# Third layer of a recommendation tower weighted on VectorE, the last products packed ahead of a store, and weights loaded behind the first step's chunks

## The chip, the cores and the metric

The kernel runs on one core of a Trainium2 chip. The metric is the device time of one execution in microseconds (us). Engines: PE is TensorE (matrix products and transposes), ACT is ScalarE, DVE is VectorE, POOL is GpSimd, and SP is the engine that issues most DMAs. A name with a q behind it (SPq) is an engine's sequencer, where DMAs are issued.

## What is computed

For 2048 samples there is a dense vector of 128 numbers and 26 ids, each of which picks a row of 128 numbers from its own table (nine of the tables with 1000 rows are handled apart, see below). The 27 vectors of a sample are multiplied with each other, pair by pair, and the 351 products go through three dense layers:

```python
e = jnp.stack([tbl_0[ids[:, 0]], ..., tbl_25[ids[:, 25]]], axis=1)
T = jnp.concatenate([r_dense[:, None, :], e], axis=1)          # 27 vectors
z = jnp.einsum('bnd,bmd->bnm', T, T)[:, iu0, iu1]              # pairs n < m
h = jnp.concatenate([z, r_dense], axis=1)                      # 479 numbers
h = jnp.maximum(h @ W_top1 + b_top1, 0.0)                      # 512
h = jnp.maximum(h @ W_top2 + b_top2, 0.0)                      # 256
y = h @ W_top3                                                 # 1
```

## The kernel before, in words

**Tiling.** The batch is cut into eight steps (k = 0 to 7) of 256 samples, and a step into two tiles of 128. Each engine runs a program of its own, written out by hand, and they meet at semaphores.

**Vectors.** 17 fields are gathered: POOL issues one indirect DMA per field and tile (L416), 272 in all, into a ring of 19 slots of `rows`; a slot comes free when PE has transposed it (L415). PE transposes them in chunks of four, `rows0` for the first tile and `rows1` for the second (L472; the last chunk of a tile is one gather and the dense vector). The other nine fields are looked up by products: their tables lie in SBUF, split into a high and a low part (ACT L573, DVE L684), DVE makes one-hot columns from the ids (L694; eight instructions a field, in two pieces, in a ring of four pieces), and PE multiplies (L454, `onehot` chunks of two fields). Both kinds of chunk go through three PSUM banks `ps_vec` and are copied to `vecs` by ACT (L589), and by DVE for every second `rows1` chunk (L703).

**Pairs.** A pair set is four products of vectors with themselves for 16 samples (L487); there are eight a tile, `pairs0` and `pairs1`, in three banks, copied to `prods` by ACT (even ones, L597) and DVE (odd ones, L710). The first set of a tile waits for all its vectors to be copied (L480, L481). SP writes the products of a step to DRAM with four DMAs and reads them back transposed with nine, `packed` (L290, L296).

**Layers.** The layers of step k - 1 run inside step k: `packed` is rounded to a high and a low part (L605 on ACT, L714 on DVE), first layer in four blocks and second in two on PE, each product as three (L493 to L495), relus on ACT (L621, L622, L627), low parts on DVE (L725). The third layer, `mlp3` (L535), is two products of 256 columns with the two columns of w3 (L540), summed in PSUM; ACT copies y (L631) and SP stores it (L319). `h2` and `y_sb` lie in the buffer of `h1`, so ACT's second block of the next first layer waits until y is stored (L618), and PE's first block until y is copied (L503).

**Order.** Each step begins with `FIRST_ORDER` (step 0) or `LATER_ORDER` (the others): one-hot and `rows0` chunks. What follows is `REST` (L76), and in the last step `LAST_REST` (L81), where the layers of step 6 come behind all pair sets; behind that follow the layers of step 7. PE, ACT and DVE all walk through these lists. SP's order is its own (L352 to L396): ids of step 0 and tables, dense vectors, all ids, ids of step 1 (each load waits until DVE has used the old ids, L305), the weights (five DMAs, 1.5 MB) and three small ones, and then for each step writes, packs, loads of ids and dense vectors (each dense load waits for PE's last transposes of that tile, L311), and the store of y of the step before. For the last step `last_pack` (L340) writes half of the products and packs five of nine groups, while POOL does the other half (L421 to L431). The weights are rounded in step 1: by ACT behind each `rows0` chunk (L650), by DVE at `LOW_WEIGHTS_AFTER` (L89).

Of the kernel before, what the change touches and what calls it, by code (L numbers as in the profile page):

```python
# [6 lines left out]
F32 = mybir.dt.float32  # L7
# [50 lines left out]
def bass_dlrm_tower(nc, dense, ids, ids_onehot, tables, w1, b1, w2, b2, w3, out):  # L58
# [13 lines left out]
    assert sorted(FIRST_ORDER) == sorted(LATER_ORDER)  # L72
    STEP_CHUNKS = len(LATER_ORDER) + len(SECOND_ORDER)

# [3 lines left out]
            ("rows1", 3), ("mlp1", 3), ("mlp2", 0), ("rows1", 4), ("mlp3", 0)  # L78
            ) + tuple(("pairs1", u) for u in range(8))
# [15 lines left out]
    def chunk_order(k):  # L95
        return (FIRST_ORDER if k == 0 else LATER_ORDER) + SECOND_ORDER

# [47 lines left out]
    with ExitStack() as ctx:  # L145
# [38 lines left out]
        w3_sb = sb("w3_sb", [P, KH2], F32)  # L184
        b1_sb = sb("b1_sb", [P, KH1], F32)
# [55 lines left out]
        s_h2 = sem("h2_ready")  # L241
        s_m3 = sem("mlp3_in_psum")
# [59 lines left out]
        def _(sp):  # L302
# [66 lines left out]
            for i in range(W1_PIECES):  # L369
                sp.dma_start(w1_raw[:, i * W1_CHUNKS:(i + 1) * W1_CHUNKS],  # L370
                             w1[:, i * W1_CHUNKS:(i + 1) * W1_CHUNKS, :]).then_inc(s_w_in[i], 16)
            sp.dma_start(w2_raw[:], w2).then_inc(s_w_in[W1_PIECES], 16)
            sp.dma_start(w3_sb[:], w3).then_inc(s_small_in, 16)
            sp.dma_start(b1_sb[:], b1).then_inc(s_small_in, 16)
            sp.dma_start(b2_sb[:], b2).then_inc(s_small_in, 16)

            for k in range(STEPS):
# [56 lines left out]
        def _(pe):  # L434
# [40 lines left out]
            def pair_set(k, t, u):  # L475
                p = k * SETS_OF_STEP + t * SETS + u
                if u == 0:

                    last = k * STEP_CHUNKS + (STEP_CHUNKS if t else len(LATER_ORDER)) - 1
                    pe.wait_ge(s_vec_act, copied_by(False, last))  # L480
                    wait(pe, s_vec_dve, copied_by(True, last))  # L481
# [53 lines left out]
            def mlp3(k):  # L535
                if k == 0:
                    pe.wait_ge(s_small_in, 48)
                for kk in range(KH2):
                    pe.wait_ge(s_h2, KH2 * k + kk + 1)
                    mm = nc.tensor.matmul(ps_mlp[0][0:1, 0:STEP], w3_sb[:, kk:kk + 1], h2[:, kk, :],  # L540
                                          start=(kk == 0), stop=(kk == KH2 - 1))
                mm.then_inc(s_m3, 1)

            for k in range(STEPS):
                for kind, c in FIRST_ORDER if k == 0 else LATER_ORDER:
# [23 lines left out]
        def _(act):  # L569
# [63 lines left out]
            for k in range(STEPS):  # L633
# [7 lines left out]
                for kind, c in FIRST_ORDER if k == 0 else LATER_ORDER:  # L641
# [37 lines left out]
        def _(dve):  # L679
            def split_low(n):  # L680
                dve.wait_ge(s_split_hi, n + 1)
                wait(dve, s_split_lo, n)
                _, _, raw, hi, lo = splits[n]
                nc.vector.tensor_tensor(lo, raw, hi.bitcast(F32), ALU.subtract).then_inc(s_split_lo, 1)  # L684

            def onehot_piece(k, q):
# [5 lines left out]
                wait(dve, s_onehot, piece)  # L692
                for r in range(HALF):
# [33 lines left out]

            nc.vector.memset(packed[:], 0.0).then_inc(s_pad, 1)
# [5 lines left out]
            for k in range(STEPS):  # L734
# [4 lines left out]
                for kind, n in rest_of_step(k):  # L739
# [6 lines left out]
                    elif kind == "pairs1" and n % 2:  # L746
                        copy_set(k, 1, n)
                        if n == 3 and k + 1 < STEPS:
# [3 lines left out]
                    elif kind == "mlp1":  # L752
# [9 lines left out]
            for f in range(KH1):  # L762
                mlp1(STEPS - 1, f)

# [41 lines left out]
```

## Time and profile before

| | us |
|---|---|
| median of 3 runs | 411.43 (411.23 to 411.76) |
| the profiled execution | 411.99 |
| its span, from the first to the last instruction | 410.1 |
| PE busy | 362.4 (88%) |
| POOL busy | 274.7 (67%) |
| DVE busy | 239.1 (58%) |
| ACT busy | 218.7 (53%) |
| mean granted clock of PE | 0.963 of full |

The chain of waits is followed back from the last instruction, at each step to what released it or to the instruction before it on its engine. In this profile 78% of the span on that chain is PE, 8% DMA, 5% ACT and 4% SP's sequencer. A timeline merges equal instructions of one engine (xN), and what stands in brackets is the idle time ahead of the group and what ended it. Times are counted from the span's start. A product of f32r operands and 256 columns appears as one record; an f32 product, such as the third layer's or a pair product, as two.

### The profile page before, as it was taken

The numbers are of one execution on the slowest core, as the hardware profiler recorded it, in microseconds if no ns is written. First come the engines' busy times: TensorE is split into PE (matmuls) and PEld (weight loads), VectorE is DVE, ScalarE is ACT, GpSimd is POOL, SyncE is SP. The second block draws the span as 40 slices with busy tenths as digits, with TensorE's granted clock in tenths as the row PEclk, the third lists the DMA queues.
The fourth block names the chain that finished last, engine by engine and source line by source line (L and its number), as shares of the span: only waits on it lengthen the run. The fifth ranks groups of instructions, "written<-read, shape, count | busy, mean of one in ns | idle before, by whom it ended". The sixth has DMA issues, their size and how long they took to land.

```text
span 410.1 us, 8139 instructions
## 1 busy us (share of the span) xinstructions
PE 362.4 (88%) x3072; PEld 348.5 (85%) x3072; DVE 239.1 (58%) x719; ACT 218.7 (53%) x312; POOL 274.7 (67%) x285
## 2 busy tenths in 40 slices
PE   0676859999999999999999999999999999989447
PEld 0575848989899999989999989999999999989346
DVE  0588426876668474856577456847484758653111
ACT  1348624556554656466546655465556564654213
POOL 6767677777777777777777776777777777721020
PEclk9969977999999999999999999999999999999959
DMA  4999892773249922873269524872289325301110
GB/s 113 245 235 175 105 252 61 126 166 82 61 95 155 137 56 60 140 151 93 59 125 153 108 58 101 143 134 55 67 161 123 90 59 119 91 22 35 34 38 2
DMA packets 47839, 43.93 MB, mean 107 GB/s; under 512 B 29305, under 2 KB 40603, under 8 KB 47801
## 3 DMA queue, kind: packets, MB, share of 16 engines
q1 hardware_dynamic: 38809, 25.04, 35.3%
q0 software_dynamic: 8992, 18.37, 17.5%
q8 instruction: 25, 0.41, 0.4%
q14 instruction: 13, 0.11, 0.1%
HBM read 37.84 MB, written 5.55 MB: 106 GB/s over the span
## 4 chain that ended last, share of the span: by engine, by line
PE 78%; DMA 8%; ACT 5%; SPq 4%; issue 3%; POOL 1%; DVE 1%; DVEq 0%; ACTq 0%
PE ps_vec L454 29%; PE ps_pair L487 23%; PE ps_mlp L493 6%; PE ps_vec L472 6%; PE ps_mlp L495 6%; PE ps_mlp L494 6%; DMA tab_lo_raw<-tbl 4%; ACT vecs L589 3%; SPq L317 3%; DMA rows<-tbl,idx 3%; PE ps_mlp L540 2%; POOL rows L416 1%; DVE onehot L694 1%; DMA products<-prods 1%; DMA packed<-products 1%
## 5 line engine op out<-in xcount | busy, mean ns | idle before, releaser
L416 POOL DMA_INDIRECT rows<-tbl,idx x272 | 270.2, 993 | 89.8 <-issue 74.1
L454 PE MATMUL ps_vec<-onehot,tab_hi 125*128 125x256 f32 x576 | 149.0, 296 | 21.5 <-DVE tab_lo L684 14.1
L694 DVE TENSOR_SCALAR onehot<-ids_bc 125x256 fp32r<-125x256 f32 x576 | 148.1, 319 | 25.7 <-ACT ids_bc L579 9.1
L589 ACT ACTIVATE vecs<-ps_vec 128x512 f32<-128x512 f32 (+1 forms) x104 | 106.3, 1133 | 75.8 <-PE ps_vec L454 68.1
L454 PE MATMUL ps_vec<-onehot,tab_lo 125*128 125x256 f32 x576 | 144.3, 288 | 0.0
L454 PEld LDWEIGHTS ps_vec<-onehot,tab_hi 125*128 125x128 f32 x576 | 113.4, 197 | 23.7 <-issue 21.5
L454 PEld LDWEIGHTS ps_vec<-onehot,tab_lo 125*128 125x128 f32 x576 | 113.6, 197 | 0.0
L487 PEld LDWEIGHTS ps_pair<-vecs 128*107 128x107 f32 x1024 | 100.2, 176 | 12.1 <-ACT vecs L589 12.1
L487 PE MATMUL ps_pair<-vecs 128*107 128x104 f32 x1024 | 103.5, 261 | 7.0 <-ACT vecs L589 7.0
L710 DVE COPY prods<-ps_pair 107x416 f32<-107x416 f32 x64 | 37.9, 592 | 86.4 <-PE ps_pair L487 86.3
L597 ACT ACTIVATE prods<-ps_pair 107x416 f32<-107x416 f32 x64 | 33.3, 520 | 41.1 <-PE ps_pair L487 36.0
L493 PE MATMUL ps_mlp<-feat_hi,w_hi 128*128 128x256 f32 x128 | 39.1, 306 | 11.5 <-DVE packed_lo L714 10.4
L472 PE MATMUL ps_vec<-ident,rows 128*128 128x128 f32 x272 | 43.0, 278 | 5.1 <-DMA rows<-tbl,idx 5.1
L495 PE MATMUL ps_mlp<-feat_hi,w_lo 128*128 128x256 f32 x128 | 37.2, 291 | 0.0
L472 PEld LDWEIGHTS ps_vec<-ident,rows 128*128 128x128 f32 x272 | 32.2, 143 | 5.8 <-issue 3.0
L493 PEld LDWEIGHTS ps_mlp<-feat_hi,w_hi 128*128 128x128 f32 x128 | 25.6, 200 | 12.3 <-issue 11.1
L725 DVE TENSOR_TENSOR h_lo<-h,h_hi 128x256 fp32r<-128x256 f32 x32 | 13.7, 429 | 27.6 <-ACT h_hi L622 27.2
L621 ACT ACTIVATE h<-ps_mlp,b_sb 128x256 f32<-128x256 f32 x32 | 15.2, 475 | 25.8 <-PE ps_mlp L495 25.8
L494 PE MATMUL ps_mlp<-packed_lo,w_hi 128*128 128x256 f32 x96 | 28.0, 292 | 0.0
L579 ACT ACTIVATE ids_bc<-ids_bc,row_base 128x768 f32<-128x768 int32 x24 | 22.2, 926 | 7.5 <-DMA ids_bc<-ids_onehot 7.5
L495 PEld LDWEIGHTS ps_mlp<-feat_hi,w_lo 128*128 128x128 f32 x128 | 25.6, 200 | 0.0
L703 DVE COPY vecs<-ps_vec 128x512 f32<-128x512 f32 x16 | 18.9, 1179 | 6.7 <-PE ps_vec L472 6.7
(36 smaller groups left out, 229.9 us busy)
## 6 DMA issues: line engine op xcount, KB each, us to landing
ids_bc<-ids_onehot SPq DMA_DIRECT2D x24, 384.0 KB, 9.4
products<-prods SPq DMA_DIRECT2D x30, 169.0 KB
rows<-tbl,idx POOLq DMA_INDIRECT x272
tab_lo_raw<-tbl SPq DMA_DIRECT2D x9, 448.0 KB
dense_in<-dense SPq DMA_DIRECT2D x16, 64.0 KB, 6.8
w_lo_raw<-w SPq DMA_DIRECT2D x4, 256.0 KB, 12.4
packed<-products SPq DMA_DIRECT2D x8, 78.0 KB
w_lo_raw<-w SPq DMA_DIRECT2D x1, 512.0 KB, 12.0
```

Source lines behind the costliest of these rows:

```text
L416: nc.gpsimd.indirect_dma_start(out=rows[:, i % ROW_SLOTS, :], out_offset=None, in_=tables[f], in_offset=bass.IndirectOffsetOnAxis(ap=idx[: ...
L454: mm = nc.tensor.matmul(ps_vec[j % VEC_BANKS][:, (i % 2) * STEP:(i % 2 + 1) * STEP], tab[0:TABLE_PARTS, i, row, :], onehot[0:TABLE_PARTS, ...
L472: mm = nc.tensor.transpose(ps_vec[j % VEC_BANKS][:, at:at + TILE], src, ident[:])
L487: mm = nc.tensor.matmul(ps_pair[p % PAIR_BANKS][0:QUAD_ROWS, i * QUAD_SIDE:(i + 1) * QUAD_SIDE], four.rearrange("p s n -> p (s n)")[:, 0:Q ...
L493: nc.tensor.matmul(acc, w_hi, x_hi, start=first, stop=False)
L494: nc.tensor.matmul(acc, w_hi, x_lo, start=False, stop=False)
L495: return nc.tensor.matmul(acc, w_lo, x_hi, start=False, stop=last)
L579: nc.scalar.activation(row_off[:, fields], ids_bc[:, fields], ACT.Identity, bias=row_base[:]).then_inc(s_row_off, 1)
L589: nc.scalar.activation(dst, src, ACT.Copy).then_inc(s_vec_act, 1)
L597: nc.scalar.activation(dst, src, ACT.Copy).then_inc(s_prod_act, 1)
L694: mk = nc.vector.tensor_scalar(onehot[0:TABLE_PARTS, piece % RING, r, :], row_off[0:TABLE_PARTS, i, :], float(half * HALF + r), None, ALU. ...
L710: nc.vector.tensor_copy(dst, src).then_inc(s_prod_dve, 1)
```

## The change

- `FIRST_ORDER` is now the old `LATER_ORDER`, for all steps: in step 0 the first `rows0` chunk is transposed behind the first one-hot chunk and not behind the second.
- `REST`: in steps 1 to 6 `mlp3` comes behind the fourth pair set of the second tile, and not in front of the first.
- `mlp3` on PE is one product with a column of ones. Ahead of it DVE multiplies the first half of `h2` with the first column of w3 and adds the second half times the second column, in place, with a wait between. It does so behind its copy of pair set 1 of the second tile, and in the last step behind the low parts of the first layer.
- SP loads the weights and small operands behind the dense loads of step 0 in its program, not ahead of them, and stores y of step 6 behind the writes and packs of step 7, not ahead.
- In step 0 DVE's split of a table waits for the one-hot pieces ahead of it, and the pieces wait for the split.

```diff
-    FIRST_ORDER = (("onehot", 0), ("onehot", 1), ("rows0", 0), ("onehot", 2), ("rows0", 1), ("onehot", 3),
-                   ("rows0", 2), ("rows0", 3), ("onehot", 4), ("rows0", 4))
-    LATER_ORDER = tuple((kind, c) for c in range(5) for kind in ("onehot", "rows0"))
+    FIRST_ORDER = tuple((kind, c) for c in range(5) for kind in ("onehot", "rows0"))
...
-            ("rows1", 3), ("mlp1", 3), ("mlp2", 0), ("rows1", 4), ("mlp3", 0)
-            ) + tuple(("pairs1", u) for u in range(8))
+            ("rows1", 3), ("mlp1", 3), ("mlp2", 0), ("rows1", 4), ("pairs1", 0), ("pairs1", 1),
+            ("pairs1", 2), ("pairs1", 3), ("mlp3", 0)) + tuple(("pairs1", u) for u in range(4, 8))
...
+        ones = sb("ones", [P, 1], F32)
...
+            def load_weights():
+                for i in range(W1_PIECES):
+                    sp.dma_start(w1_raw[:, i * W1_CHUNKS:(i + 1) * W1_CHUNKS],
+                                 w1[:, i * W1_CHUNKS:(i + 1) * W1_CHUNKS, :]).then_inc(s_w_in[i], 16)
+                sp.dma_start(w2_raw[:], w2).then_inc(s_w_in[W1_PIECES], 16)
+                sp.dma_start(w3_sb[:], w3).then_inc(s_small_in, 16)
+                sp.dma_start(b1_sb[:], b1).then_inc(s_small_in, 16)
+                sp.dma_start(b2_sb[:], b2).then_inc(s_small_in, 16)
...
             load_ids(1, 2)
-            for i in range(W1_PIECES):
...
-            sp.dma_start(b2_sb[:], b2).then_inc(s_small_in, 16)
-
             for k in range(STEPS):
...
                 if more:
                     load_dense(k + 1, 0)
                     load_dense(k + 1, 1)
-                if k:
+                if not k:
+                    load_weights()
+                elif more:
                     store_y(k - 1)
             last_pack(STEPS - 1)
+            store_y(STEPS - 2)
             store_y(STEPS - 1)
...
             def mlp3(k):
                 if k == 0:
-                    pe.wait_ge(s_small_in, 48)
-                for kk in range(KH2):
-                    pe.wait_ge(s_h2, KH2 * k + kk + 1)
-                    mm = nc.tensor.matmul(ps_mlp[0][0:1, 0:STEP], w3_sb[:, kk:kk + 1], h2[:, kk, :],
-                                          start=(kk == 0), stop=(kk == KH2 - 1))
-                mm.then_inc(s_m3, 1)
+                    pe.wait_ge(s_ones, 1)
+                pe.wait_ge(s_h2_sum, k + 1)
+                nc.tensor.matmul(ps_mlp[0][0:1, 0:STEP], ones[:], h2[:, 0, :], start=True, stop=True).then_inc(s_m3, 1)
...
             def split_low(n):
                 dve.wait_ge(s_split_hi, n + 1)
                 wait(dve, s_split_lo, n)
+                if n < NO:
+                    dve.wait_ge(s_onehot, 2 * n + 2 if 2 * n < AHEAD else 2 * n)
...
                 wait(dve, s_onehot, piece)
+                if k == 0:
+                    wait(dve, s_split_lo, i if q < AHEAD else i + 1)
...
+            def mlp3(k):
+                if k == 0:
+                    dve.wait_ge(s_small_in, 48)
+                dve.wait_ge(s_h2, KH2 * (k + 1))
+                nc.vector.tensor_scalar(h2[:, 0, :], h2[:, 0, :], w3_sb[:, 0:1], None, ALU.mult).then_inc(s_h2_part, 1)
+                dve.wait_ge(s_h2_part, k + 1)
+                nc.vector.scalar_tensor_tensor(h2[:, 0, :], h2[:, 1, :], w3_sb[:, 1:2], h2[:, 0, :],
+                                               ALU.mult, ALU.add).then_inc(s_h2_sum, 1)
+
+            nc.vector.memset(ones[:], 1.0).then_inc(s_ones, 1)
...
                         copy_set(k, 1, n)
+                        if n == 1 and k and k + 1 < STEPS:
+                            mlp3(k - 1)
...
+                    elif kind == "mlp2" and k + 1 == STEPS:
+                        mlp3(k - 1)
...
             for f in range(KH1):
                 mlp1(STEPS - 1, f)
+            mlp3(STEPS - 1)
```

## Rows read from the trace of the kernel before

**Rows 1.** The page: PE's busy time, and its granted clock in 40 slices
```profile
PE 362.4 (88%) x3072; PEld 348.5 (85%) x3072; DVE 239.1 (58%) x719; ACT 218.7 (53%) x312; POOL 274.7 (67%) x285
...
PEclk9969977999999999999999999999999999999959
```

**Rows 2.** Chain of waits, steps 3 and 4 (start us, length us, what)
```profile
198.80 1.01 PE ps_mlp L540 x4
199.81 6.20 PE ps_pair L487 x64
...
244.03 6.20 PE ps_pair L487 x64
```

**Rows 3.** Timeline of PE, end of step 0
```profile
57.34 1.09 PE L472 MATMUL ps_vec<-ident,rows 128*128 128x128 f32 x4 [2.85 <-DMA rows<-tbl,idx]
```

**Rows 4.** Chain of waits, end of step 0
```profile
49.99 10.54 DMA rows<-tbl,idx
60.66 1.53 PE ps_vec L472 x6
...
63.06 8.00 PE ps_pair L487 x64
71.05 3.86 PE ps_vec L454 x32
```

**Rows 5.** Busy time in a window (length, PE, PEld, DVE, ACT, POOL, PEclk, DMA share, GB/s)
```profile
56.00:57.00 1.00, 0.00 (x0) 0.00 (x0) 0.00 (x0) 0.00 (x0) 0.77 (x1) 0.75 1.01 367
```

**Rows 6.** DMA queues from 38 to 54 us (packets, MB, share); q0 POOL's, q1 SP's
```profile
q1 hardware_dynamic: 1294, 1.19, 71.2%
q0 software_dynamic: 188, 0.38, 11.5%
```

**Rows 7.** DMA queues from 54 to 60 us
```profile
q1 hardware_dynamic: 907, 1.39, 71.3%
q0 software_dynamic: 277, 0.57, 28.7%
```

**Rows 8.** Timeline of POOL: the last gather, and the product writes of step 7
```profile
360.67 0.94 POOL L416 DMA_INDIRECT rows<-tbl,idx  x1 [0.30 <-issue]
375.29 1.65 POOL L290 DMA_DIRECT2D products<-prods  x2 [13.68 <-issue]
```

**Rows 9.** Chain of waits, from step 7's pair sets to the end
```profile
367.73 6.24 PE ps_pair L487 x64
...
382.41 0.48 ACT h L627
...
384.00 0.62 ACT h L631
384.98 0.84 SPq L290
...
393.65 0.85 ACT feat_hi L605
...
395.63 0.55 PE ps_mlp L493
...
406.38 0.48 ACT h L627
```

**Rows 10.** Timeline of SP: issues of the first layer's weights
```profile
45.25 6.82 SPq L370 DMA_DIRECT2D w_lo_raw<-w  x4
```

**Rows 11.** Timeline of ACT: first rounding of weights, step 1
```profile
76.98 0.71 ACT L573 ACTIVATE w_hi<-w_lo_raw 128x512 fp32r<-128x512 f32 x1
```

**Rows 12.** Chain of waits in step 0 on DVE, two pieces of one-hots
```profile
36.65 0.90 DVE onehot L694 x4
37.54 0.03 issue
...
37.67 0.16 DVE onehot L694
```

**Rows 13.** Timeline of ACT: copy of the second tile's last chunk, step 3
```profile
198.99 0.67 ACT L589 ACTIVATE vecs<-ps_vec 128x256 f32<-128x256 f32 x1
```

**Rows 14.** The page: the low parts of the first layer on DVE
```profile
L725 DVE TENSOR_TENSOR h_lo<-h,h_hi 128x256 fp32r<-128x256 f32 x32 | 13.7, 429 | 27.6 <-ACT h_hi L622 27.2
```

More of the change, by code:

```diff
@@ L65, in bass_dlrm_tower @@
     VEC_BANKS = 3
-    FIRST_ORDER = (("onehot", 0), ("onehot", 1), ("rows0", 0), ("onehot", 2), ("rows0", 1), ("onehot", 3),
-                   ("rows0", 2), ("rows0", 3), ("onehot", 4), ("rows0", 4))
-    LATER_ORDER = tuple((kind, c) for c in range(5) for kind in ("onehot", "rows0"))
+    FIRST_ORDER = tuple((kind, c) for c in range(5) for kind in ("onehot", "rows0"))
     SECOND_ORDER = tuple(("rows1", c) for c in range(ROWS_CHUNKS))
-    assert sorted(FIRST_ORDER) == sorted(LATER_ORDER)
-    STEP_CHUNKS = len(LATER_ORDER) + len(SECOND_ORDER)
+    STEP_CHUNKS = len(FIRST_ORDER) + len(SECOND_ORDER)
     REST = (("rows1", 0), ("pairs0", 0), ("pairs0", 1), ("pairs0", 2), ("pairs0", 3), ("pairs0", 4), ("pairs0", 5),
             ("rows1", 1), ("pairs0", 6), ("pairs0", 7), ("mlp1", 0), ("rows1", 2), ("mlp1", 1), ("mlp1", 2),
-            ("rows1", 3), ("mlp1", 3), ("mlp2", 0), ("rows1", 4), ("mlp3", 0)
-            ) + tuple(("pairs1", u) for u in range(8))
+            ("rows1", 3), ("mlp1", 3), ("mlp2", 0), ("rows1", 4), ("pairs1", 0), ("pairs1", 1),
+            ("pairs1", 2), ("pairs1", 3), ("mlp3", 0)) + tuple(("pairs1", u) for u in range(4, 8))
     LAST_REST = (("rows1", 0), ("pairs0", 0), ("pairs0", 1), ("pairs0", 2), ("pairs0", 3), ("rows1", 1), ("pairs0", 4),
@@ L95, in chunk_order @@
     def chunk_order(k):
-        return (FIRST_ORDER if k == 0 else LATER_ORDER) + SECOND_ORDER
+        return FIRST_ORDER + SECOND_ORDER
     def chunk_on_dve(kind, c):
@@ L241, in bass_dlrm_tower @@
         s_h2 = sem("h2_ready")
+        s_h2_part = sem("h2_first_half_weighted")
+        s_h2_sum = sem("h2_weighted_sum_ready")
+        s_ones = sem("ones_ready")
         s_m3 = sem("mlp3_in_psum")
@@ L368, in _ @@
             load_ids(1, 2)
-            for i in range(W1_PIECES):
[L370 to L374, printed above, removed]
-            sp.dma_start(b2_sb[:], b2).then_inc(s_small_in, 16)
             for k in range(STEPS):
@@ L477, in pair_set @@
                 if u == 0:
-                    last = k * STEP_CHUNKS + (STEP_CHUNKS if t else len(LATER_ORDER)) - 1
+                    last = k * STEP_CHUNKS + (STEP_CHUNKS if t else len(FIRST_ORDER)) - 1
                     pe.wait_ge(s_vec_act, copied_by(False, last))
@@ L536, in mlp3 @@
                 if k == 0:
-                    pe.wait_ge(s_small_in, 48)
-                for kk in range(KH2):
-                    pe.wait_ge(s_h2, KH2 * k + kk + 1)
-                    mm = nc.tensor.matmul(ps_mlp[0][0:1, 0:STEP], w3_sb[:, kk:kk + 1], h2[:, kk, :],
-                                          start=(kk == 0), stop=(kk == KH2 - 1))
-                mm.then_inc(s_m3, 1)
+                    pe.wait_ge(s_ones, 1)
+                pe.wait_ge(s_h2_sum, k + 1)
+                nc.tensor.matmul(ps_mlp[0][0:1, 0:STEP], ones[:], h2[:, 0, :], start=True, stop=True).then_inc(s_m3, 1)
             for k in range(STEPS):
-                for kind, c in FIRST_ORDER if k == 0 else LATER_ORDER:
+                for kind, c in FIRST_ORDER:
                     if kind == "onehot":
@@ L640, in _ @@
                     row_offsets(0, 0)
-                for kind, c in FIRST_ORDER if k == 0 else LATER_ORDER:
+                for kind, c in FIRST_ORDER:
                     if k == 0 and kind == "onehot":
```

## The prediction

> **What bounds the kernel now.** I read the page first, then the chain of waits stretch by stretch, then timelines of single engines where the chain left PE. PE is busy 88% of the span and its clock stands at 9 or above in all but a handful of the slices [rows 1]; from step 1 to step 6 the chain hardly leaves PE, with a period of 244.03 - 199.81 = 44.2 us a step [rows 2]. So in the middle a microsecond of PE work is a microsecond of time, and a microsecond elsewhere is none. The chain leaves PE for long at two places.
>
> One is the end of step 0. PE finishes the pair sets of tile 0 at 57.34 - 2.85 = 54.5 us and waits for gathers [rows 3]. The chunk that it needs last lands at 60.5, 10.5 us after its last gather was issued, and the pair sets of tile 1 begin at 63.06 and take 8.00 us instead of 6.20 [rows 2, 4], because the granted clock fell while PE idled (0.75 of full in the microsecond from 56, so between the two levels, 2.4 and 1.2 GHz) [rows 5]. What held the gathers: from 38 to 54 us SP's queue (the id broadcasts above all) had 71% of the DMA time and the gathers moved 0.38 MB, 5.8 gathers of 64 KB, half the pace at which POOL issues them (0.94 + 0.30 = 1.24 us each); from 54 to 60 the weights ran, 1.39 MB at 71%, and the gathers caught up with 0.57 MB [rows 6, 7, 8].
>
> The other is the last step. The pair sets end at 367.73 + 6.24 = 373.97 and are copied by about 374.6 (POOL's own two product writes leave at 375.29), but SP sits in the store of y of step 6 and issues its two at 384.98 only; written, packed and rounded, they let the first layer begin at 395.63 [rows 8, 9]. It begins at half clock (slice 39 shows 5) [rows 1, 9].
>
> **The change part by part.** The sum is made against the profiled execution, 411.99 us (span 410.1 and 1.9 around it); the median of the runs is 411.43, 0.56 less, and I subtract from that.
>
> *Weights behind step 0's chunks.* Eight DMAs leave SP's queue at 45.25 and come back behind the two dense loads, thus after PE's last transposes of step 0, at about 57. The gathers then have nothing but the id broadcasts against them. Their 0.57 MB took 28.7% of 6 us; alone they need 1.7 us, so the backlog is gone between 55.7 and, if nothing changes, 60.5. POOL also issues earlier: the first chunk of rows is now transposed behind the first one-hot chunk, so slots come free sooner. I take 56.5, near the lower end, since what ran beside them is gone entirely. The pair sets of tile 1 followed the last chunk by 63.06 - 60.66 = 2.4 us at half clock; at full clock I take 1.9. They begin at 58.4: 4.7 us earlier. With idle pieces of 1 to 2 us the clock should hold (it held for 2 us of idling after 54.5) [rows 5], which gives 8.00 - 6.20 = 1.8 more. **Gain 6.5**, bounds 2 and 7.5 (best: transposes at once at 54.9, less 0.6 for the next part).
> Moved behind: SP's write of step 0's products waits for all pair sets of step 0, copied by about 65, and the weights' issues need some 7 us (4 took 6.82 under load), so until 57 + 7 + 2 = 66 [rows 10]; the write is about 1 us late and its readers have 20 us. The first rounding of weights in step 1 comes 5.9 us after the step begins (76.98 - 71.05), so at about 70.5 [rows 4, 11]; weights moved 1.39 MB in 6 us beside gathers, so they are there by 65. No cost.
>
> *Order of step 0 and VectorE's new waits.* Transposing rows earlier fills a gap of PE and costs nothing; VectorE paces the last tables. Each table adds two waits of VectorE on itself, one before the split and one behind it. The nearest price: 0.12 us between the end of the fourth one-hot and the next behind such a wait, plus an overlap of 0.07 lost [rows 12]: 0.2 each, 0.4 a table, over the last three about 1.0, of which PE's spare transposes take back 0.4. **Loss 0.6, only if the gathers are not later than PE**; in my forecast they are, so 0. (The Trainium skill, VectorE: DVE Perf Modes, "The DRAIN you can't avoid", says that a semaphore between VectorE instructions costs nothing extra. The rows show 0.2; by the page the loss would be 0 and the best case 0.6 better, the forecast the same.)
>
> *Third layer, steps 1 to 6.* Before, the two products take 1.01 us between the last transposes and tile 1's pair sets [rows 2]. But the pair sets need ACT's copy of these transposes, which ends at 198.99 + 0.67 = 199.66, and PE begins them at 199.81: the products lay in a wait. Taking them away frees 0.1 us at most; I take 0 [rows 2, 13]. After, one product (half of 1.01, 0.51) stands between the fourth and the fifth pair set, where PE has no wait. In front of it VectorE makes two instructions of 128x256 behind its second copy: I take 0.25 (a one-hot of the same size has 0.90 / 4) and 0.43 (h_lo) with 0.12 between them [rows 12, 14], 0.8 in the gap of 0.9 before its next copy. It ends within 0.1 us of PE's fourth set. So 0.51 + 0.1 + 0.05 = 0.65 a step; **loss 3.9** over six. Bounds: -3.0 (a gain, if the 0.51 comes off the path after all) and +6 (PE waits 0.4 each time).
>
> *Last step.* SP writes at 374.7 instead of 384.98 [rows 9]. From write to rounding took 393.65 - 384.98 = 8.7 us with POOL's half long written; all four writes together cost perhaps 1 to 1.6 more: 384.4 to 385. ACT has to make y of step 6 first: its h is ready at 382.41 + 0.9 (two of 0.48), VectorE's two take 0.9 with the waits, PE 0.55 with its wake, y 0.62, so 385.4. Rounding follows at once, 385.5 instead of 393.65. The first layer begins at 387.4: **gain 8.2**. On top, PE's idle pieces before it are 1.5, 0.8 and 1.5 us, none as long as the 2.0 after which the clock fell in step 0, so it should hold: the whole from 395.63 to the last h (406.38) is 10.75, against 8.4 for the same layers from 373.97 to 382.41. **Gain 2.4**. The last y has VectorE in front of it with no cover: two instructions and waits 0.9, the second h in front of them instead of beside a product 0.4, less one product 0.5: **loss 0.8**. Part sum 9.8, bounds 5 and 10.4.
> The store of y of step 6 is now behind the packs; ACT needs it at the second block, 2 us later: hidden.
>
> Sum: 6.5 - 3.9 + 9.8 = 12.4 less. 411.43 - 12.4 = 399.0.
>
> **The rivals.**
> *The id broadcasts starve the gathers, the weights don't.* For it: the backlog was made between 38 and 54, when no weight moved. Then the last chunk lands at about 59, step 0 gains 2.4 and no clock: 411.43 - (2.4 - 3.9 + 9.8) = 403.1. Against it: POOL is earlier. (The Trainium skill, DMA: Bandwidth & Descriptors, "Queues, rings and completion order", has each engine alternate between queues packet by packet, so that a backlog drains slowly behind large packets; the trace agrees from 54 to 60, 28.7 against 71.3, and not from 38 to 54, where the gathers had 11.5 with a backlog waiting.)
> *The clock falls before the last layers.* The three idle pieces together are 3.8 us with 0.9 of work between them; then 2.4 is not gained: 401.4.
> *The middle gains.* If the old products are truly on the path, 3.0 gained instead of 3.9 lost: 392.1. Against it stands ACT's copy ending 0.15 us before the sets begin.
> *The last packs are no earlier*, because the writes or POOL's packs wait for something I don't see; then 9.8 becomes -1.6 (two late y): 410.4.
> *Slower: weights too late.* ACT would sit in its first rounding of step 1 and the three banks fill, so PE stops. It decides once the first piece lands by the whole gain, 12.4, behind the 70.5 at which ACT asks, at 83, 26 us after its issue. A landing at 85 gives 413.4. Under the worst load seen 1.39 MB moved in 6 us.
>
> **How the numbers follow.** Forecast 0.52, broadcasts 0.20, clock 0.12, middle gains 0.06, packs no earlier 0.05, slower 0.03, and 0.02 in none. The range 395.5 to 403.8 holds the first three with the bounds of their terms (best 411.43 - 7.5 + 3.9 - 10.4 = 397.4, and 2 less if the middle costs 0.3 a step); it leaves out the rest, 0.16. A change under 0.2% (0.8 us) can't be told from none. Faster by over that 0.95, same 0.02, slower 0.03.
>
> **What would show it.** Pair sets of tile 1 in step 0 from about 58.4 at 6.2 us; weights issued from about 57; the chain in step 1 without a stop at their rounding; a period of 44.9 us in steps 2 to 6, with the product of ones at 0.51 inside the pair sets; SP's last product writes at the end of the pair sets, and 2 us from y of step 6 to the first layer at full clock. I am wrong if the period falls, or if PE still stands 5 us at the end of step 0.

## The result: 404.18 us, 1.8% faster

The median of 4 runs is 404.18 us (403.44 to 404.35) against 411.44 for the kernel before beside it (411.23 to 411.76); the ratio is 0.982 (0.980 to 0.983). The forecast was 399.0 with a range to 403.8: the direction is right, the gain is 7.3 us and not 12.4. The profiled execution took 404.1 us with a span of 401.9, 8.2 less than the span before.

The page of the kernel after: PE has 4.2 us less of busy time than before [rows 1], of which eight third layers of 0.55 us instead of 1.01 are 3.7. Its clock no longer dips in the sixth and seventh slices. It still does in the next to last.
```profile
PE 358.2 (89%) x3056; PEld 344.3 (86%) x3056; DVE 247.6 (62%) x736; ACT 218.5 (54%) x312; POOL 276.1 (69%) x285
...
PEclk9989999999999999999999999999999999999969
```

The chain of waits of the kernel after (start, length, what) carries the whole comparison:
```profile
37.11 1.01 DVE onehot L700 x4
...
39.49 1.24 DVE tab_lo L688
40.85 1.02 DVE onehot L700 x4
...
49.38 4.76 PE ps_pair L492 x48
...
58.63 6.27 PE ps_pair L492 x64
64.90 3.86 PE ps_vec L459 x32
...
150.08 3.26 PE ps_pair L492 x32
153.34 0.55 PE ps_mlp L544 x2
153.89 3.19 PE ps_pair L492 x32
...
194.81 3.26 PE ps_pair L492 x32
...
336.13 3.85 PE ps_vec L459 x32
...
365.38 6.26 PE ps_pair L492 x64
...
372.32 0.84 SPq L291
373.21 6.56 DMA products<-prods
...
380.50 1.59 POOL packed L297 x3
382.09 2.35 DMA packed<-products
384.52 0.85 ACT feat_hi L607
385.40 0.97 DVE packed_lo L720
386.50 0.55 PE ps_mlp L498
397.31 0.85 ACT h L629 x2
398.57 0.50 DVE h L740
```

It can be cut at four points, where both chains stand on PE:

| stretch | before | after | gain | forecast |
|---|---|---|---|---|
| start to step 1 (one-hot products) | 71.05 | 64.90 | 6.15 | 6.5 |
| steps 1 to 6 | 267.42 | 271.23 | -3.81 | -3.9 |
| step 7 up to its last pair set | 35.50 | 35.51 | 0 | 0 |
| from there to the first layer on packed products | 21.66 | 14.86 | 6.8 | 8.2 |
| from there to the end of the span | 14.47 | 15.40 | -0.93 | +2.4 - 0.8 |
| span | 410.1 | 401.9 | 8.2 | 12.4 |

(Steps 1 to 6 run from 71.05 to 338.47 before and from 64.90 to 336.13 after.) The last microsecond between 8.2 and 7.3 isn't in the kernel: the profiled execution of before lay 0.56 above its median, and 2.2 us lie around the new span where 1.9 lay around the old.

Step 0. Before, PE waited for gathers twice, 2.85 us [rows 3] and 2.24 us, 5.1 together:
```profile
60.66 1.30 PE L472 MATMUL ps_vec<-ident,rows 128*128 128x128 f32 x5 [2.24 <-DMA rows<-tbl,idx]
```
PE's timeline of the kernel after has a stop of 0.23 in their place, and the pair sets take 6.27 instead of 8.00 us.
```profile
49.38 4.76 PE L492 MATMUL ps_pair<-vecs 128*107 128x104 f32 x48 [0.62 <-ACT vecs L591]
...
55.92 1.31 PE L477 MATMUL ps_vec<-ident,rows 128*128 128x128 f32 x8
57.46 0.30 PE L477 MATMUL ps_vec<-ident,rows 128*128 128x128 f32 x1 [0.23 <-issue]
```

The last step. PE's timeline ahead of the last layers has three idle pieces, and the third is 2.73 us long, not 1.5; the windows of the same stretch (length, PE, PEld, DVE, ACT, POOL busy, PEclk, DMA share, GB/s) show what follows: the granted clock is 1.00, which is 2.4 GHz, until 385, 0.70 in the next microsecond and 0.50, which is 1.2 GHz, as the layers begin.
```profile
381.87 0.59 PE L544 MATMUL ps_mlp<-h,ones 128*1 128x256 f32 x2 [1.49 <-DVE h L740]
383.16 0.38 PE L498 MATMUL ps_mlp<-feat_hi,w_hi 128*128 128x256 f32 x1 [0.70 <-ACT h L633]
...
386.50 0.55 PE L498 MATMUL ps_mlp<-feat_hi,w_hi 128*128 128x256 f32 x1 [2.73 <-DVE packed_lo L720]
```
```profile
384.00:385.00 1.00, 0.00 (x0) 0.00 (x0) 0.00 (x0) 0.48 (x1) 0.00 (x0) 1.00 0.00 0
385.00:386.00 1.00, 0.00 (x0) 0.00 (x0) 0.60 (x1) 0.36 (x1) 0.00 (x0) 0.70 0.00 0
386.00:387.00 1.00, 0.50 (x2) 0.53 (x3) 0.35 (x1) 0.00 (x0) 0.00 (x0) 0.50 0.00 0
```

### The profile page after: what moved, and what is told of

Read it like the earlier page. It is cut to its first block, busy times and chain, and to the rows that moved or that the text cites. A ratio compares the mean times of both kernels' runs of the same rounds, so it can differ in the third digit from the quotient of the medians.

```text
span 401.9 us, 8140 instructions
## 1 busy us (share of the span) xinstructions
PE 358.2 (89%) x3056; PEld 344.3 (86%) x3056; DVE 247.6 (62%) x736; ACT 218.5 (54%) x312; POOL 276.1 (69%) x285
## 4 chain that ended last, share of the span: by engine, by line
PE 77%; DVE 6%; ACT 6%; DMA 5%; issue 2%; SPq 2%; POOL 0%; DVEq 0%; ACTq 0%
PE ps_vec L459 30%; PE ps_pair L492 25%; PE ps_vec L477 6%; PE ps_mlp L498 5%; PE ps_mlp L499 5%; PE ps_mlp L500 5%; ACT vecs L591 4%; DVE onehot L700 4%; DMA tab_lo_raw<-tbl 3%; DVE tab_lo L688 2%; DMA products<-prods 2%; ACT h L629 1%; SPq L318 1%; PE ps_mlp L544 1%; DMA packed<-products 1%
## 5 line engine op out<-in xcount | busy, mean ns | idle before, releaser
L459 PE MATMUL ps_vec<-onehot,tab_hi 125*128 125x256 f32 x576 | 148.8, 296 | 22.0 <-DVE tab_lo L688 14.3
L492 PEld LDWEIGHTS ps_pair<-vecs 128*107 128x107 f32 x1024 | 98.9, 174 | 18.8 <-ACT vecs L591 16.2
L492 PE MATMUL ps_pair<-vecs 128*107 128x104 f32 x1024 | 103.2, 259 | 12.4 <-ACT vecs L591 12.4
L499 PEld LDWEIGHTS ps_mlp<-packed_lo,w_hi 128*128 128x128 f32 x96 | 19.3, 201 | 0.0
```

Of the source, the lines that this page charges most:

```text
L459: mm = nc.tensor.matmul(ps_vec[j % VEC_BANKS][:, (i % 2) * STEP:(i % 2 + 1) * STEP], tab[0:TABLE_PARTS, i, row, :], onehot[0:TABLE_PARTS, ...
L492: mm = nc.tensor.matmul(ps_pair[p % PAIR_BANKS][0:QUAD_ROWS, i * QUAD_SIDE:(i + 1) * QUAD_SIDE], four.rearrange("p s n -> p (s n)")[:, 0:Q ...
L499: nc.tensor.matmul(acc, w_hi, x_lo, start=False, stop=False)
```

## The experiments

Fifteen kernels were run, on "after" or on "before" as each says. The medians of the kernel before beside them were 411.42 (first four), 410.89 (e5, e6, e7, e9), 410.88 (e10, e11, e12, e8) and 411.43 (e13 to e15). Ratios are to these.

### The third layer

**e1_old_layer**, on after: two products at the old place, nothing on VectorE.
```diff
-            ("rows1", 3), ("mlp1", 3), ("mlp2", 0), ("rows1", 4), ("pairs1", 0), ("pairs1", 1),
-            ("pairs1", 2), ("pairs1", 3), ("mlp3", 0)) + tuple(("pairs1", u) for u in range(4, 8))
+            ("rows1", 3), ("mlp1", 3), ("mlp2", 0), ("rows1", 4), ("mlp3", 0)
+            ) + tuple(("pairs1", u) for u in range(8))
...
-                pe.wait_ge(s_h2_sum, k + 1)
-                nc.tensor.matmul(ps_mlp[0][0:1, 0:STEP], ones[:], h2[:, 0, :], start=True, stop=True).then_inc(s_m3, 1)
+                for kk in range(KH2):
+                    pe.wait_ge(s_h2, KH2 * k + kk + 1)
+                    mm = nc.tensor.matmul(ps_mlp[0][0:1, 0:STEP], w3_sb[:, kk:kk + 1], h2[:, kk, :],
+                                          start=(kk == 0), stop=(kk == KH2 - 1))
+                mm.then_inc(s_m3, 1)
```


> The changed kernel with the third layer as it was: two products of PE with w3, in front of the second tile's pair sets, nothing of it on VectorE. Theory: in steps 1 to 6 the two products lie in the wait for ScalarE's copy and cost nothing, while the one product inside the pair sets costs 0.6 us a step; the last step pays 0.9 us for VectorE in front of the last y. So 404.2 - 3.8 - 0.9 = 399.5 us, and the period of steps 3 to 6 goes from 44.8 back to 44.1 to 44.2 us. Rival (the period grew for another reason, such as the gathers or the one-hots being nearer to PE now): the period stays above 44.6 and the time is 403 or more.

Measured: 399.23 us (398.69 to 399.62), ratio 0.971 (0.968 to 0.975); 5.0 us less than after. Its chain of waits:
```profile
147.53 1.01 PE ps_mlp L545 x4
148.53 6.20 PE ps_pair L492 x64
...
192.96 6.20 PE ps_pair L492 x64
```
The period is 192.96 - 148.53 = 44.4 where after has 194.81 - 150.08 = 44.7, and over steps 1 to 6 e1 takes 267.58 us against 271.23: 3.65 less. The other profiles agree: with the old layer these steps take 267.4 to 268.4 us in ten kernels (e9, with 271.3, is apart, see below), with the new one 270.5 to 271.4 in five, so the cost lies between 2.1 and 4.0 us. In the last step it is 1.36 shorter behind the pair sets. Its first step was 0.7 shorter and its step 7 up to the pair sets 0.6 longer, which nearly cancel. The edit that was to take work from PE costs 5 us.

**e12_old_place_one**, on e1: in steps 1 to 6 only the first of the two products is made, so the second half of h2 is left out of y there.
```diff
-                for kk in range(KH2):
-                    pe.wait_ge(s_h2, KH2 * k + kk + 1)
+                for kk in range(1 if k < STEPS - 2 else KH2):
+                    pe.wait_ge(s_h2, KH2 * k + (KH2 if k < STEPS - 2 else kk + 1))
...
-                                          start=(kk == 0), stop=(kk == KH2 - 1))
+                                          start=(kk == 0), stop=(kk == KH2 - 1 or k < STEPS - 2))
```


> The changed kernel with the third layer as before, and in steps 1 to 6 only the first of its two products (the second half of the third layer is left out there). Theory: at that place both lie in the wait for ScalarE's copy of the last transposes, so leaving one out gives nothing: 399.2 us. Rival (products at that place are on the path): 399.2 - 3.1 = 396.1 us.

Measured: 398.62 us (398.41 to 398.88), ratio 0.970. The timeline of PE:
```profile
147.95 0.59 PE L545 MATMUL ps_mlp<-h,w_sb 128*1 128x256 f32 x2 [0.36 <-ACT h L632]
148.52 6.27 PE L492 MATMUL ps_pair<-vecs 128*107 128x104 f32 x64
```
The pair sets begin at 148.52 with one product, at 148.53 with two: halving the work at that place moves nothing. It lies under ACT's copy of the last transposes, as the forecast had it. The medians differ by 0.6 us and the ranges overlap; the periods are 44.4, 44.4, 44.4, 44.1 and 44.7 against 44.5, 44.4, 44.4, 44.1 and 44.1 in e1, so I don't read a gain from it.

**e11_product_twice**, on after: the product of ones made twice in steps 1 to 6.
```diff
                 pe.wait_ge(s_h2_sum, k + 1)
+                if k < STEPS - 2:
+                    nc.tensor.matmul(ps_mlp[0][0:1, 0:STEP], ones[:], h2[:, 0, :], start=True, stop=True)
                 nc.tensor.matmul(ps_mlp[0][0:1, 0:STEP], ones[:], h2[:, 0, :], start=True, stop=True).then_inc(s_m3, 1)
```


> The changed kernel with the product of ones made twice in steps 1 to 6, at its place between the pair sets. Theory: PE has no wait there, so each costs its full 0.51 us: 404.2 + 3.1 = 407.3 us. Rival (a slack behind it, in ScalarE's or VectorE's copies, takes it up, and what costs in the changed kernel is VectorE's part): within 1 us of 404.2.

Measured: 405.83 us (404.81 to 406.80). The chain of waits:
```profile
149.44 3.26 PE ps_pair L492 x32
152.70 0.55 PE ps_mlp L545 x2
153.25 0.43 PE ps_mlp L546 x2
...
194.69 3.26 PE ps_pair L492 x32
```
The period is 45.25, 0.5 more than after, and the second product's 0.43 stands on the chain in full. Steps 1 to 6 take 273.71 us in this profile, 2.48 more than after, 0.41 for each product. The time rose by 1.65 us only and not by 3; in the profile step 0 was 0.8 shorter. At the new place a product costs its length, at the old one nothing.

### The last step

**e4_store_first**, on after: the store of y of step 6 again ahead of the last writes and packs.
```diff
-            last_pack(STEPS - 1)
             store_y(STEPS - 2)
+            last_pack(STEPS - 1)
```


> The changed kernel with the store of y of step 6 ahead of the last writes and packs again. Theory: SP's two writes leave 0.9 us behind that y, some 12 us behind the last pair set instead of 0.6, and the first layer of step 7 begins 22.7 us behind it instead of 14.8: 404.2 + 7.9 = 412 us. Rival (POOL's half is what is late): within 1 us of 404.

Measured: 410.1 us (409.12 to 411.58), ratio 0.997; 5.9 more than after. The chain of waits:
```profile
364.15 6.24 PE ps_pair L492 x64
...
382.24 0.84 SPq L291
383.12 3.44 DMA products<-prods
...
392.99 0.55 PE ps_mlp L498
```
Counted from the end of the pair sets (370.39), SP's write leaves at 11.9 us instead of 0.7, thus 11.2 later, yet the first layer begins at 22.6 instead of 14.9, 7.7 later: the product DMAs take 3.44 us here, because POOL's two writes are long done. In the kernel after SP's two have POOL's two beside them and take 6.56. (The pair sets of this profile ended 1.3 us earlier, and its layers were 0.4 shorter, which makes the rest of the 5.9.)

**e5_filler**, on after: products whose result nobody reads, into a pair bank that is free, 10 ahead of the third layer of step 6 and 16 ahead of the wait for `packed`.
```diff
+            def filler(n):
+                for _ in range(n):
+                    nc.tensor.matmul(ps_pair[0][:, 0:STEP], w2_hi[:, 0, 0:P], w1_hi[:, 0, 0:STEP], start=True, stop=True)
...
                         mlp2(k - 1)
+                        if k == STEPS - 1:
+                            pe.wait_ge(s_prod_act, STEPS * SETS_OF_STEP // 2)
+                            pe.wait_ge(s_prod_dve, STEPS * SETS_OF_STEP // 2)
+                            filler(10)
...
                     elif f == 0 and c == 0:
+                        if k == STEPS - 1:
+                            filler(16)
                         pe.wait_ge(s_packed_hi, k + 1)
```


> The changed kernel with 10 products of 256 columns that nobody reads ahead of the third layer of step 6, and 16 in the wait for the rounded products of step 7, both into a free bank: 1.2 us in an idle piece of 1.49 and 1.9 us in one of 2.73. Theory: the clock fell because of what PE left idle there; it stays at full, the layers of step 7 take 8.4 us instead of 10.8, and the time is 404.2 - 2.4 = 401.8 us. Rival (the clock falls there for another reason, or the products delay the layers as much): 404 or more.

Measured: 400.84 us (399.42 to 401.21), ratio 0.973; 3.3 less than after. Its windows and, from its chain, the last h:
```profile
385.00:386.00 1.00, 0.69 (x6) 0.48 (x5) 0.88 (x1) 0.08 (x1) 0.00 (x0) 1.00 0.00 0
386.00:387.00 1.00, 0.78 (x6) 0.81 (x7) 0.08 (x1) 0.00 (x0) 0.00 (x0) 1.00 0.00 0
```
```profile
394.51 0.85 ACT h L639 x2
```
The first layer begins at 386.22, so the layers take 394.51 - 386.22 = 8.3 us against 397.31 - 386.50 = 10.8 after. The same products in the same order, 2.5 us apart by the clock alone: idling makes it fall, and useless work holds it. Which of the three idle pieces did it e5 doesn't say, since it fills the first and the third. e1 has only 0.21 us in place of the first, the same 0.70, and then this:
```profile
382.65 0.55 PE L498 MATMUL ps_mlp<-feat_hi,w_hi 128*128 128x256 f32 x1 [3.45 <-DVE packed_lo L723]
```
Its granted clock is 0.85 in the microsecond from 380 and 0.50 from 381, so the first piece isn't needed for the fall.

### Step 0

**e3_weights_early**, on after: the weights back ahead of the loop over the steps.
```diff
             load_ids(1, 2)
+            load_weights()
             for k in range(STEPS):
...
-                if not k:
-                    load_weights()
-                elif more:
+                if k and more:
```


> The changed kernel with the weights loaded where they were, ahead of step 0's dense loads of the next step. Theory: the weights kept the gathers back, so PE waits 3 to 5 us for them at the end of step 0 and the clock falls: 408 us. Rival one (the new order of step 0, which lets POOL issue earlier, did it): 404.5. Rival two (id broadcasts alone): 404 too, with the same packets of POOL's queue between 38 and 54 us.

Measured: 404.48 us (401.66 to 406.56), ratio 0.982 (0.976 to 0.987). Undoing the edit to which I gave the whole 6.5 us moves the median by 0.3. The spread of its runs is 4.9 us, that of the kernel after 0.9, so the edit may be worth 2 us in either direction. In its profile, the longest of its four runs, PE has idle pieces of 0.90 and 0.76 us ahead of the pair sets of the second tile, and these take 7.90: the granted clock falls when PE has been at work again for over a microsecond.
```profile
59.00:60.00 1.00, 1.00 (x11) 1.00 (x12) 0.00 (x0) 0.04 (x1) 0.70 (x2) 1.00 0.99 320
60.00:61.00 1.00, 1.00 (x9) 1.00 (x8) 0.00 (x0) 0.47 (x1) 0.91 (x1) 0.51 0.94 300
```

**e2_no_self_waits**, on after: VectorE's new waits on itself taken out.
```diff
-                if n < NO:
-                    dve.wait_ge(s_onehot, 2 * n + 2 if 2 * n < AHEAD else 2 * n)
...
-                if k == 0:
-                    wait(dve, s_split_lo, i if q < AHEAD else i + 1)
```


> The changed kernel without VectorE's waits on itself between table splits and one-hot pieces in step 0. Theory: VectorE paces seven tables at 3.75 us instead of 3.1, so the first pair sets of step 0 begin at 47.8 us instead of 49.4 and all behind them moves by 1.6: 402.6 us. Rival: the gathers of the second tile become the later ones again, PE waits for them behind the first tile's pair sets, and the time stays at 404.

Measured: 403.24 us (402.6 to 404.7, and 409.1 for the profiled execution), ratio 0.982 (0.978 to 0.986). The chain of waits shows VectorE at a table in 41.88 - 38.79 = 3.09 us, where the kernel after has 40.85 - 37.11 = 3.74:
```profile
38.79 1.02 DVE onehot L696 x4
...
41.88 1.02 DVE onehot L696 x4
```
And yet only about 1 us is gained at the median, within the spread of the runs. PE comes 2.9 us earlier to the pair sets of the first tile (46.49 instead of 49.38) and then waits for gathers. How long is not to be taken from this profile, whose execution lasted 4 us longer than any other of this kernel:
```profile
57.21 1.09 PE L477 MATMUL ps_vec<-ident,rows 128*128 128x128 f32 x4 [3.58 <-DMA rows<-tbl,idx]
```

Neither edit alone is worth much when taken out. Are they anything when put in? **e6_weights_only**, on before: the eight DMAs of weights and small operands moved behind the dense loads of step 0, nothing else.
```diff
-            for i in range(W1_PIECES):
...
-            sp.dma_start(b2_sb[:], b2).then_inc(s_small_in, 16)
...
+                if not k:
+                    for i in range(W1_PIECES):
...
+                    sp.dma_start(b2_sb[:], b2).then_inc(s_small_in, 16)
                 if k:
                     store_y(k - 1)
```


> The kernel before with one part of the change: weights and small operands loaded behind step 0's dense loads. The prediction's theory: without the weights the backlog of gathers is gone by 56.5 us, the pair sets of tile 1 begin at 58.4 and at full clock: 411.4 - 6.5 = 405 us. Theory now (the weights cost little, as putting them back into the changed kernel showed): PE still waits 3 us or more behind the first tile's pair sets, the clock falls, 409 to 411 us.

Measured: 409.01 us (407.33 to 410.39), ratio 0.995 (0.992 to 0.998). PE's waits shrink to 0.79, 0.43 and 0.91 us in this profile, and the pair sets begin at 58.26, where the forecast had them (58.4). But they take 7.72: none of PE's idle pieces reaches 1 us, and the granted clock is 0.50 from 58 all the same.

**e7_order_only**, on before: `FIRST_ORDER` is `LATER_ORDER`.
```diff
-    FIRST_ORDER = (("onehot", 0), ("onehot", 1), ("rows0", 0), ("onehot", 2), ("rows0", 1), ("onehot", 3),
-                   ("rows0", 2), ("rows0", 3), ("onehot", 4), ("rows0", 4))
     LATER_ORDER = tuple((kind, c) for c in range(5) for kind in ("onehot", "rows0"))
+    FIRST_ORDER = LATER_ORDER
```


> The kernel before with one part of the change: the order of chunks in step 0, without VectorE's waits on itself. Theory now: slots come free sooner, POOL issues the last gathers of step 0 about 3 us earlier, and the wait for them goes from 5.1 us to about 2: 406 to 408 us. The prediction's theory (the weights' packets hold the gathers whatever POOL does): still 410 or more.

Measured: 410.17 us (408.3 to 412.42), ratio 0.998 (0.995 to 1.000): 0.7 less at the median, which isn't clear of none. PE waits 3.63 us for gathers.

**e9_no_broadcast**, on before: of the ids of step 1 the second and third group of fields go into one partition instead of all 128, so the one-hots of those six fields are wrong in step 1, and SP's queue carries 0.8 MB less. It asks what starves the gathers.
```diff
+                parts = 1 if k == 1 and g > 0 else P
-                sp.dma_start(ids_bc[:, fields], ids_onehot[fields, k * STEP:(k + 1) * STEP].partition_broadcast(P)).then_inc(s_ids[g], 16)
+                sp.dma_start(ids_bc[0:parts, fields],
+                             ids_onehot[fields, k * STEP:(k + 1) * STEP].partition_broadcast(parts)).then_inc(s_ids[g], 16)
```


> The kernel before with the second and third group of ids of step 1 loaded into one partition instead of 128 (the one-hots of these six fields are then wrong in step 1; all instructions stay). Theory now: these two broadcasts are what starves the gathers from 38 to 54 us. Without them PE doesn't wait behind the first tile's pair sets and the clock holds: tile 1's pair sets begin at 57 instead of 63 us and take 6.2, so 403 to 404 us. Rival (the weights, which then follow 9 us sooner, hold the gathers as well): 408 or more.

Measured: 407.75 us (405.69 to 409.26), ratio 0.991 (0.988 to 0.994). Its DMA queues from 38 to 54 us (packets, MB, share):
```profile
q1 hardware_dynamic: 1947, 2.07, 54.3%
q0 software_dynamic: 365, 0.74, 16.6%
```
The gathers (q0) moved 0.74 MB where they had moved 0.38 [rows 6], with all 1.5 MB of weights running in that same stretch. PE waits 0.55 us and the pair sets begin at 57.18 and take 6.24, the whole of what was foreseen for step 0. So the broadcasts starve the gathers, and the weights without them don't. Beside the broadcasts the weights take their part too: in e6, with the broadcasts whole and the weights away, the gathers moved 0.60 MB in the same stretch; with the new order it is 0.51 MB without the weights (e13) and 0.45 with them (e7). Each figure is one execution. The time came 4 us short of the expected 403 to 404. In the profile step 0 ends 7.6 us earlier than before (63.42 against 71.05), step 1 gives back 2.3 and steps 2 to 6 another 1.5. In step 1 the chain runs through POOL, which issues one gather after the other from 58.9 to 78.6 us without waiting for a slot, and through the 6.3 us until the last of them lands; PE waits 1.10 and 1.75 us for gathers there. What the pace of POOL and what the landing has in this, and why steps 2 to 6 are longer, stays open.

**e13_order_weights**, **e14_order_weights_waits** and **e15_waits_only**, on before: the order and the weights together; these and VectorE's waits; the waits alone. The new lines are those of e6, e7 and, the other way round, e2.
```text
 e13 =        FIRST_ORDER = LATER_ORDER; weights behind the dense loads of step 0
 e14 = e13 +  dve.wait_ge(s_onehot, 2 * n + 2 if 2 * n < AHEAD else 2 * n) ahead of a split
              wait(dve, s_split_lo, i if q < AHEAD else i + 1) ahead of a one-hot piece in step 0
 e15 =        only the two waits of e14
```


> The kernel before with two parts of the change: order of step 0 and weights behind the dense loads, no waits of VectorE on itself. If parts add (0.7 and 1.9): 408.3 us. Theory (the wait is a race between gathers and PE, in which each part moves one side, so that together they clear most of it): 405 us with a spread of 2 us or more, since PE asks for the gathers at 54.5 us or sooner.

> The kernel before with all three parts of the change that concern step 0. Theory: PE comes 2.5 us later to the gathers, which are there; no wait, full clock: tile 1's pair sets begin at 58 to 58.6 us, and the time is 411 - 6.2 = 405 us with a spread under 2 us. Rival (VectorE's waits only cost): 1 us or more above the kernel without them.

> The kernel before with VectorE's waits on itself alone. Theory: PE comes to the gathers 1.6 us later and they land when they did: a wait shorter by as much, the same end, 411 us within 0.5. Rival (the waits are on the path): 412.5.

Measured: e13 408.44 us (405.85 to 409.46), ratio 0.993 (0.991 to 0.995); e14 405.85 (405.07 to 406.37), 0.986 (0.981 to 0.991); e15 412.32 (411.44 to 413.07), 1.002 (1.000 to 1.004). The waits alone cost 0.9 or nothing, and on top of the other two they gain 2.6. e13 is what the prediction summed for step 0, with the waits at 0: it gains 3.0 and not 6.5. PE's timeline in e13 and in e14:
```profile
56.70 1.43 PE L472 MATMUL ps_vec<-ident,rows 128*128 128x128 f32 x5 [3.11 <-DMA rows<-tbl,idx]
```
```profile
56.17 1.15 PE L472 MATMUL ps_vec<-ident,rows 128*128 128x128 f32 x9
```
In e13 the chunk is there at 56.70 and PE has been asking since 53.6; in e14 PE asks at 56.17 and finds all its rows. How much earlier the gathers came in e14 can't be read where nobody waits for them. What can be read is that PE has one idle piece ahead of the pair sets, 1.15 us for ACT's copy, where e13 has 3.11 and 0.76, and that the granted clock stays at 1.00: the pair sets take 6.27 us in e14 and 7.93 in e13, and begin at 58.58 and 59.11. A slower VectorE hides the wait in front of PE and keeps the clock. How much idling it takes to lose the clock no length of a piece tells: 0.55 and 1.08 us left it at 1.00 in e9, 0.90 and 0.76 did not in e3.

### Together

**e10_layer_filler**, on after: the third layer of e1 and the filler of e5, with 3 and 26 products. **e8_best** is e10 without VectorE's waits.
```text
 e10 = e1 with filler(3) ahead of the third layer of step 6, filler(26) ahead of the wait for packed
 e8  = e10 without the lines that e2 takes out
```


> The same with VectorE's waits on itself kept. Theory: the third layer's 5.0 us and the clock's 2.9 add up: 404.2 - 5.0 - 2.9 = 396.3 us. Rival (with the third layer off the path the clock holds by itself or falls anyway): 399.

> The changed kernel with the third layer as before, without VectorE's waits on itself, and with products that nobody reads (3 ahead of the third layer of step 6, 26 in the wait for the rounded products of step 7) to hold the clock. If the three add up: 399.2 - 2.9 - 1 = 395.5 us. Theory: the gathers of step 0 come at times that differ from run to run, so without the waits PE meets them too early in some runs: a wider spread than the next kernel, median 395 to 397. Rival (waits cost what they delay): 394.8.

Measured: e10 396.57 us (395.98 to 397.33), ratio 0.965 (0.963 to 0.968); e8 397.93 (396.97 to 398.72), 0.969 (0.967 to 0.971). e10 is 7.6 us faster than the kernel after and 14.3 faster than the one before. Its filler is worth 2.7 over e1. Taking the waits out loses 1.4 at the median, though the ranges of the two overlap: in e8's profile PE waits 1.23 us for gathers and the pair sets behind that take 7.87.

## Why the prediction was right and wrong, step by step

**Third layer: right, in mechanism and size.** Forecast -3.9, measured -3.81 in steps 1 to 6 and -3.65 by e1, with the old products shown to be covered (e12) and the new one to be paid in full (e11). The step held best because every term was a row: an instruction of 0.51 against an idle of ACT's making. The agreement to 0.1 us has luck in it: from the second tile of step 1 to that of step 6 the five periods grew over before by 1.11, 0.32, 0.49, 0.66 and 0.71 us, not by 0.65 each, and why they differ wasn't followed. The rival in which the middle gains is out. With its last y the edit costs 5.0 us.

**Last packs: mechanism right, size off.** From SP's write to the rounding I had 8.7 us plus "1 to 1.6 more" for all four writes together; it took 384.52 - 372.32 = 12.2, 3.5 more, of which the writes are 3.1 (6.56 against 3.44 in e4). The first layer began 14.9 us behind the pair sets, not 13.4, so 6.8 was gained and not 8.2. I had a row for the writes with half of them done and none for four at once, took a guess between, and did not carry twice the time as the other bound. e4 gives 5.9 us for this edit as a whole.

**Clock before the last layers: wrong, and the largest part of the miss.** The step was "none as long as the 2.0 after which the clock fell in step 0, so it should hold". It rested on the term above: with the packs 1.4 later the third idle piece grew to 2.73 us, and the clock went to half before the layers. They took 10.8 as before, and the 2.4 us were not gained. The rival "the clock falls before the last layers" (0.12) is what happened, and e5 confirms it with 2.5 us in the layers. That the third piece alone would have done it isn't shown; e1, with 0.21, 0.70 and 3.45 us, says that the first wasn't needed. The rule in the step fails by itself too: in e3 and e6 the clock fell with no idle piece as long as 1 us. With twice the time of the writes as a bound, this rival would have had the better chance.

**Step 0: size right, cause wrong.** Forecast 6.5, measured 6.15, and 5.6 when the three edits are made alone (e14). But the step gave all of it to the weights and to a clock that holds at idle pieces of 1 to 2 us, with POOL's earlier issues as a help, and put 0 on VectorE's waits. The landing was about right: the last rows, forecast for 56.5, are taken up at 57.08 in e6 and at 56.70 in e13. The clock didn't hold in either (7.72 and 7.93 us for the pair sets, not 6.20): in e6 it fell at pieces under 1 us, in e13 PE asks for rows at 53.6, not at 54.5, and waits 3.11. So without the waits the step is worth 3.0 us (e13), not 6.5. Weights alone are worth 1.9 us on the kernel before (e6) and 0.3 on the kernel after (e3), the new order 0.7 (e7), the waits -0.9 (e15), and all three 5.6. e9 shows that the id broadcasts starve the gathers from 38 to 54 us; that was the first rival, and the first half of its condition was met while its outcome was not. It said that the chunk would then land at about 59, with 2.4 us gained and no clock. In fact the gathers still catch up earlier once the weights are away, and PE comes later, 49.38 instead of 47.79. Both narrow the wait, and the 1.7 us of clock come as well. That the sum was right is luck: one error (the clock that was to hold) met another (waits of VectorE that pay). VectorE's waits were priced at 0.4 a table and cost 0.65.

On that price the trace and a page differ. The Trainium skill, VectorE: DVE Perf Modes, "The DRAIN you can't avoid", has a semaphore between two VectorE instructions cost nothing extra, measured there on eight equal copies; a table takes 3.09 us without and 3.74 with the waits, so here they cost 0.65, and the measurement decides.

**Arithmetic.** 12.4 less 2.4 (clock), 1.4 (writes) and 0.35 (step 0) is 8.25, the 8.2 by which the spans differ. The profile of before being 0.56 above its median, and 0.3 us more around the new span, make it 7.3. The single edits sum to 5.6 (e14) + 5.9 (e4) - 5.0 (e1) = 6.5; the missing 0.8 is within what the runs of step 0 spread. The upper end of the range, 403.8, came from no sum: the bounds stated for the terms (a gain of 2, a loss of 6, a gain of 5) would have given 411.43 - 2 + 6 - 5 = 410.4, and the clock rival with 1.4 us of writes on top of it is 402.8 already, which left 1 us for everything else.

**Open.** How far the three edits of step 0 act by the gathers and how far by PE's timing. Between 46 and 54 us the gathers moved 0.27 MB before, 0.46 in e13 and 0.65 in e14, so the waits may also have left them more room; the runs don't divide the 2.6 us between the two. With the rest of the change in place the waits aren't shown to pay: without them e2 takes 0.9 us less than after, and e8 1.4 more than e10, both with overlapping ranges. A kernel in which only the broadcasts are moved behind the gathers would show what they cost; it wasn't tried.

## What to carry to other kernels

Before work is moved off an engine, look whether it lies in a wait: two products under ACT's copy cost nothing, and one product between two pair sets cost 0.4 to 0.6 us each time. Before a wait in front of PE is priced, ask how long PE idles there: idle pieces of 1.49, 0.70 and 2.73 us also cost 2.5 us of clock behind them, and two of under 1 us cost 1.6 in e3. Where the wait can't be removed, products that nobody reads hold the clock (e5, e10). Edits to the two sides of one meeting point can be worth 5.6 us together and 2 at most alone, so undoing them one by one is no measure of either.

## What the runs showed of the hardware

- SP's two product writes take 6.56 us from issue to landing with POOL's two beside them, and 3.44 with those done (e4). Pulling a transfer 11.2 us forward beside another of its kind gave 3.1 back.
- Fewer instructions in a queue can be slower than more: unread products shortened the kernel by 3.3 us (e5), and waits of VectorE on itself by 2.6 (e14 against e13).
- The granted clock can fall after PE is back at work. In e3 it is 1.00 from 59 to 60 us and 0.51 in the next microsecond, with PE busy throughout both and idle pieces of 0.90 and 0.76 us before them.
- From 38 to 54 us the gathers moved 0.38 MB beside the broadcasts of ids, and 0.74 MB with two of these cut to one partition and all the weights beside them. In the first case they had 188 packets against 1294 with a backlog waiting [rows 6]. The Trainium skill, DMA: Bandwidth & Descriptors, "Queues, rings and completion order", has the engines alternate between queues packet by packet; these counts, and the 277 against 907 from 54 to 60 us [rows 7], aren't one for one. Whether a packet of the profile is one of that page's, and what holds the gathers beyond it, no run here shows.
